# The last tile's two networks without folded weights, two evacuations moved to VectorE, and new orders of all four engines

## The chip, the cores and the metric

The kernel runs on all 8 cores of one Trainium2 chip, each with its own two sequences of a batch of 16; the cores exchange nothing. The metric is the time of one launch on the device in microseconds (us), that of the slowest core. TensorE multiplies matrices, VectorE and GpSimd work element by element, ScalarE evaluates functions and copies, SyncE issues DMAs. In rows of the profile they are PE (PEld for its weight loads), DVE, POOL, ACT and SP.

## What is computed

For x of shape (16, 512, 128), four residual blocks, each on a layer norm of x over its 128 channels:

```
x = x + hash_attention(layernorm(x))      # 16 heads of 8; scores of a head q.q, plus -10000 where hash bits differ
x = x + ffn(layernorm(x))
x = x + causal_attention(layernorm(x))    # one head of 128
x = x + ffn(layernorm(x))

def ffn(x):                               # x_prev is x one token earlier, 0 for the first
    xr = mu_r * x + (1 - mu_r) * x_prev
    xk = mu_k * x + (1 - mu_k) * x_prev
    return sigmoid(xr @ W_r.T) * (square(relu(xk @ W_k.T)) @ W_v.T)
```

The first attention gives each token and head two bits, by the signs of products with a hash vector, one as a query and one as a key; a key counts only where its bit is the query's. In the first attention keys and queries are the same projection.

## The kernel before

**Sizes.** A core holds x for two batches (b = 0, 1) of 512 tokens, as four tiles of 128 tokens each. All is float32, but for the projection of the first attention, which is split in two half-precision parts: `hi`, its rounded value, and `lo`, what is left, so that a product with a matrix of ones and zeros can lay it out by heads.

**Four queues written out by hand.** Each engine has its own order (TENSOR_ORDER, VECTOR_ORDER, SCALAR_ORDER, POOL_ORDER, lines 115 to 178), a list of steps such as `pair:4.1` or `f_k:F2.4`. Each engine works its list strictly in order; semaphores connect the steps. A step that appears in several lists is done in parts by several engines. Eight kinds of evacuations and element-wise steps (FLEX, line 104: `xt`, `relu`, `sq`, `add`, `cx`, `cq`, `cv`, `pt`) are done by whichever engine has them in its list. The eight banks of PSUM: four (0 to 3) hold scores of the first attention, two of them per `pair` step; the others (4 to 7, and 0 to 3 once the last `pair` is done) go round among the other steps in TensorE's order. A step waits until the one that had its bank before has been read (`free_bank`, line 571). A `fill` step is a product of zeros whose result nobody reads (line 721); it takes a bank too.

**Head.** Batch 0 comes in two pieces of two tiles, batch 1 in one of four (PIECES, line 261). For each piece: `pre_norm` (statistics on VectorE, the power on GpSimd), `pre_xn`, `pre_turn` (transposition by TensorE), `pre_proj` (projection; ScalarE writes `hi`, line 1033, VectorE `lo`, line 1173), `pre_sq` (squares on ScalarE), `pre_sel` (rows of heads laid out by selection; `q` 3 and all of batch 1 are fetched by DMA through memory instead). `pre_v` projects the values: VectorE reads the dot products with the hash vector (`dots`, line 1209), ScalarE copies the values (`vd`, line 1054). `pre_n2`, `pre_long`, `pre_len`, `pre_dot` and `pre_bits` make the bits and the table of values by bit, `v_aug`. `c_form` multiplies two weight matrices of the causal attention once.

**First attention.** There are 32 quads n; quad n has four heads and keys and queries of 512 scores a head. `pair:n.0` and `pair:n.1` (line 782) are products of four matmuls each of a contraction over 32 rows, for two heads each; for each ScalarE takes an exponential of 128 x 1024 (line 1061) into one of six buffers. `pv:n.0` and `pv:n.1` (line 803) multiply the exponentials of quad n with values, four matmuls (eight records) each. `pair` j waits for the exponential of j-2, the only two buffers for scores. After four quads the sums are evacuated by VectorE (`evac`, line 1235), turned by TensorE and combined (`comb` and four steps after it, lines 1249 to 1272). Eight such groups g follow; each pair of groups ends two tiles of tokens.

**The rest.** The blocks after the first attention are done for five units (REST, line 108): (batch 0, tiles 0-1), (batch 0, tiles 2-3), (batch 1, tiles 0-1), (batch 1, tile 2), (batch 1, tile 3). F1 and F2 are the two networks. For unit u of network F: `f_norm`, `f_aggr`, `f_xn` (norm, VectorE and GpSimd), `f_turn` (TensorE), `xt` (evacuation), `f_step` (x less x_prev, line 1301), `f_mix` (the two mixes, line 1308), `f_k` and `f_r` (products, lines 838 to 859), `relu`, `sq`, `f_r` on ScalarE (a tanh), `f_v` (product, and gating by VectorE, line 1316), `add`. The causal attention's steps are `c_norm` to `c_pv`; `c_xn` on GpSimd adds the bias of values. `store` sends a unit out.

The last unit has ("F1", "F2") in its fourth field. For these `f_step` and `f_mix` do nothing; the mixing is in the weights. `fold` (line 1149) makes the four matrices `w_fold` and the halved `w_vf`, and TensorE multiplies x and x_prev by two matrices each and adds them up:

```python
if N.name in u.fold:
    nc.tensor.matmul(to, w_fold[:, KA, :], xt(N, u), start=True, stop=False)
    nc.tensor.matmul(to, w_fold[:, KB, :], x_prev(N, u), start=False, stop=True)
else:
    nc.tensor.matmul(to, rest_in[:, WK:WK + P], mix_k[:, u.b, u.cols], start=True, stop=True)
```

(lines 838 to 844; `f_r` alike, lines 855 to 859.) Batch 0's first units of F1 and the causal attention are done between exponentials of batch 1; from the last `pv` on only units 1 to 4 are left, in a mixed order.

## Time and profile before

| | |
|---|---|
| median of 3 runs | 116.51 us (116.39 to 116.53) |
| the profiled execution's own time | 116.12 us |
| its span (slowest core; the eight: 113.8 to 114.3) | 114.3 us |
| busy: PE, DVE, ACT, POOL | 93%, 72%, 78%, 23% of the span |
| granted clock of TensorE, mean of a core | 0.991 to 1.000 |
| instructions of PE, DVE, ACT, POOL | 1114, 329, 152, 47 |

The span goes from the first to the last instruction of a core; the time of a run also holds what lies around it. A row of a timeline gives the start, the duration and merged instructions of one kind (x4 is four of them). The duration of an instruction goes beyond the start of its follower where the two overlap in the engine's pipeline, so that the distance between starts is what a step costs on its engine. Matmuls' ends are modelled.

### The profile page before, as it was taken

What the parts mean: (1) busy time and instruction counts of PE and PEld (TensorE: products, weight loads), DVE (VectorE), ACT (ScalarE), POOL (GpSimd) and SP (SyncE); (2) the same over time, 40 slices, a digit from 0 to 9 for tenths busy, and PEclk for the clock granted to TensorE, in tenths of its full rate; (3) what the DMA queues carried; (4) which work ended last, traced back from release to release, by engine and by line L of the source; (5) the groups of instructions that cost most, each with busy time, mean ns of one, the idle gap of its engine ahead of it and who ended that gap; (6) DMA issues with size and microseconds to landing.
All of it is one profiled execution on the core that took longest, in us unless ns stands there. A gap on an engine that the chain in (4) does not pass through costs nothing.

```text
span 114.3 us, 3214 instructions; the slowest of 8 cores (113.8 to 114.3 us)
## 1 busy us (share of the span) xinstructions
PE 106.7 (93%) x1114; PEld 61.1 (53%) x1114; DVE 82.4 (72%) x329; ACT 88.7 (78%) x152; POOL 26.6 (23%) x47
## 2 busy tenths in 40 slices
...
GB/s 63 183 141 169 213 90 8 64 165 110 195 67 9 0 0 0 6 0 0 6 0 0 9 0 0 6 0 0 0 6 0 0 3 9 0 0 0 49 137 18
DMA packets 4852, 4.93 MB, mean 43 GB/s; under 512 B 480, under 2 KB 4576, under 8 KB 4832
## 3 DMA queue, kind: packets, MB, share of 16 engines
...
## 4 chain that ended last, share of the span: by engine, by line
PE 82%; ACT 6%; DVE 3%; issue 3%; DMA 2%; POOL 1%; ACTq 0%; DVEq 0%
PE banks L815 26%; PE banks L797 15%; PE banks L902 4%; PE banks L917 4%; PE banks L828 4%; PE banks L710 4%; PE banks L866 4%; ACT e_buf L1061 4%; PE banks L844 3%; PE banks L859 3%; PE banks L721 2%; DMA x_all<-x 2%; PE banks L909 2%; PE banks L886 2%; PE banks L728 1%
## 5 line engine op out<-in xcount | busy, mean ns | idle before, releaser
L1061 ACT ACTIVATE e_buf<-banks 128x1024 f32<-128x1024 f32 x64 | 61.5, 1044 | 4.0 <-PE banks L797 3.7
L815 PE MATMUL banks<-e_buf,v_aug 128*32 128x256 f32 x512 | 35.1, 386 | 0.0
L606 POOL TENSOR_TENSOR rstd<-mean_var,minus_half 128x2 f32<-128x2 f32 (+2 forms) x18 | 12.7, 704 | 43.2 <-DVE mean_var L1093 43.1
L797 PE MATMUL banks<-rows 32*128 32x256 f16 x256 | 21.8, 273 | 0.3
L815 PEld LDWEIGHTS banks<-e_buf,v_aug 128*32 128x32 f32 x512 | 12.8, 109 | 12.3 <-issue 6.8
L797 PEld LDWEIGHTS banks<-rows 32*128 32x128 f16 x256 | 6.7, 92 | 19.1 <-ACT e_buf L1061 13.8
L613 DVE TENSOR_SCALAR xn<-x_all,mean_var,rstd 128x128 f32<-128x128 f32 x32 | 10.7, 372 | 1.2 <-POOL rstd L606 1.1
L1235 DVE COPY u_sb<-banks 128x512 f32<-128x512 f32 x8 | 5.5, 691 | 5.2 <-PE banks L815 5.1
L630 POOL TENSOR_TENSOR v_aug<-vd,v_aug 128x256 f32<-128x256 f32 x2 | 1.7, 882 | 30.4 <-DVE v_aug L1126 30.4
L1086 DVE BATCH_NORM_STATS2 stats<-x_all 128x6 f32<-128x128 f32 x32 | 7.8, 282 | 1.1 <-DMA x_all<-x 0.9
L710 PE MATMUL banks<-ident,xn 128*128 128x128 f32 x32 | 6.7, 294 | 0.3 <-DVE xn L613 0.2
L902 PE MATMUL banks<-xT_b,qb 128*128 128x128 f32 (+3 forms) x16 | 5.9, 454 | 0.2 <-ACT qb L1007 0.2
L1520 PE MATMUL banks<-warm 128*128 128x512 bf16 x11 | 4.8, 585 | 1.2 <-DVE warm L1539 1.2
L1072 ACT ACTIVATE prob<-prob,exp_bias 128x128 f32<-128x128 f32 (+3 forms) x8 | 4.5, 568 | 1.7 <-DVE exp_bias L1345 1.7
L917 PE MATMUL banks<-vb,probT 128*128 128x128 f32 x40 | 5.7, 276 | 0.0
L866 PE MATMUL banks<-w_vf,act_k 128*128 128x128 f32 x32 | 5.3, 283 | 0.0
L710 PEld LDWEIGHTS banks<-ident,xn 128*128 128x128 f32 x32 | 3.9, 144 | 2.6 <-issue 1.4
L917 PEld LDWEIGHTS banks<-vb,probT 128*128 128x128 f32 x40 | 5.1, 191 | 0.3 <-issue 0.3
L828 PE MATMUL banks<-ident,u_sb 128*128 128x128 f32 x32 | 5.1, 280 | 0.2 <-DVE u_sb L1235 0.2
L1316 DVE SCALAR_TENSOR_TENSOR gated<-gate,banks 128x256 f32<-128x256 f32 (+1 forms) x10 | 3.6, 359 | 2.2 <-PE banks L866 1.9
L721 PE MATMUL banks<-warm 128*128 128x512 bf16 x13 | 4.9, 379 | 0.0
L1013 ACT COPY probT<-banks 128x128 f32<-128x128 f32 (+3 forms) x8 | 3.3, 430 | 2.0 <-PE banks L909 2.0
...
## 6 DMA issues: line engine op xcount, KB each, us to landing
...
halves_dram<-hi SPq DMA_DIRECT2D x2, 256.0 KB, 2.4
halves_dram<-lo SPq DMA_DIRECT2D x2, 256.0 KB, 2.7
...
x_all<-x SPq DMA_DIRECT2D x1, 256.0 KB, 6.1
...
```

The source lines that it names most:

```text
L606: nc.gpsimd.tensor_tensor(rstd[:, N.i, b, tiles], mean_var[:, N.i, b, tiles, 1], minus_half[:, 0:len(ts)], ALU.pow).then_inc(N.pow_ready, 1)
L613: last = nc.vector.tensor_scalar(xn[:, N.i % 3, b, t, :], x_all[:, b, t, :], mean_var[:, N.i, b, t, 0:1], rstd[:, N.i, b, t:t + 1], ALU.su ...
L710: last = nc.tensor.transpose(to[:, n * P:(n + 1) * P], xn[:, N.i % 3, b, t, :], ident[:])
L721: nc.tensor.matmul(free_bank(pe, plan, step), warm[:, 0:P], warm[:], start=True, stop=True)
L797: last = nc.tensor.matmul(s_buf[pair][:, h, r * u.width:(r + 1) * u.width], k16[own, u.b, q, (kt0 + r) * P:(kt0 + r + 1) * P], q16[own, u. ...
L815: last = nc.tensor.matmul(to[32 * h:32 * h + 32, at * u.width:(at + 1) * u.width], v_aug[:, u.b, kt, q * HQ + h, :], e_buf[:, n % E_BUFS, ...
L828: last = nc.tensor.transpose(to[:, at:at + P], u_sb[:, g % 2, of:of + P], ident[:])
L866: last = nc.tensor.matmul(to[:, n * P:(n + 1) * P], act_k[:, u.b, t * P:(t + 1) * P], w_vf[:], start=True, stop=True)
L902: nc.tensor.matmul(to[:, 0:(t + 1) * P], qb[:, u.b, t * P:(t + 1) * P], xT_b[:, u.b, 0:(t + 1) * P], start=True, stop=True).then_inc(CA.sc ...
L917: last = nc.tensor.matmul(to[:, 0:D], probT[:, t, n * P:(n + 1) * P], vb[:, u.b, n, 1:VB], start=(n == 0), stop=(n == t))
L1061: nc.scalar.activation(e_buf[:, n % E_BUFS, 2 * pair:2 * pair + 2, :], s_buf[pair], ACT.Exp, scale=SCALE_A / SPLIT ** 2).then_inc(HA.exp_d ...
L1086: ch.inc(nc.vector.bn_stats(stats[:, N.i, b, t, 0:6], x_all[:, b, t, :]))
```

## The change

REST's last unit loses its fourth field, so that nothing is folded; `f_step` and `f_mix` of F1.4 and F2.4 enter VectorE's order. Products by `w_fold` are no longer issued; the matrices are still made, by `fold`, which moves ahead of `pre_v:1` on VectorE. Piece 2 of `pre_proj` and batch 1 of `pre_v` leave ScalarE; VectorE does `hi` and the copies of `vd` for them.

```diff
-REST = [(0, 0, 2, ()), (0, 2, 2, ()), (1, 0, 2, ()), (1, 2, 1, ()), (1, 3, 1, ("F1", "F2"))]
+REST = [(0, 0, 2, ()), (0, 2, 2, ()), (1, 0, 2, ()), (1, 2, 1, ()), (1, 3, 1, ())]
...
                 elif name == "pre_proj":
                     p, piece = step[1], PIECES[step[1]]
+                    if p == 2:
+                        continue
...
                     b = step[1]
+                    if b > 0:
+                        continue
                     for k in range(2):
                         act.wait_ge(HA.dots_ready, 2 * b + k + 1)
...
                 elif name == "pre_proj":
                     p, piece = step[1], PIECES[step[1]]
+                    if p == 2:
+                        dve.wait_ge(HA.hi_ready, p)
+                        dve.wait_ge(HA.qk_summed, p + 1)
+                        nc.vector.tensor_scalar(hi[:, piece.b, piece.cols], bank_of(plan, step)[:, 0:piece.width], b_256[:], None,
+                                                ALU.add).then_inc(HA.hi_ready, 1)
                     dve.wait_ge(HA.hi_ready, p + 1)
...
                                                 ALU.add).then_inc(HA.dots_ready, 1)
+                        if b > 0:
+                            dve.wait_ge(HA.v_ready, 2 * b + k)
+                            nc.vector.tensor_copy(vd[:, b, 2 * k:2 * k + 2, :],
+                                                  bank_of(plan, step, k)[:, 0:2 * VD].rearrange("p (t n) -> p t n", t=2)[:, :, 0:D]).then_inc(HA.v_ready, 1)
```

Steps that change engine: `xt:F1.0`, `sq:F1.0`, `relu:F1.1`, `sq:F1.1`, `xt:F1.2` and `cx:1` from VectorE to ScalarE; `cv:0` and `pt:0.0` from ScalarE to VectorE; `sq:F1.2`, `add:F1.3` and `add:F2.0` from VectorE to GpSimd, `sq:F2.3` from ScalarE to GpSimd, `add:F1.0` from GpSimd to VectorE. All four orders are written anew. TensorE's has the same 264 steps, 13 of them `fill`; its end and three pieces of the others, cut:

```diff
-pre_norm:0 pre_xn:0 pre_norm:1 pre_turn:0 pre_xn:1 pre_proj:0 pre_turn:1 pre_sel:0 pre_proj:1 fill:0 pre_v:0 pair:0.0
-pair:0.1 pre_sel:1 pre_sel:2 pre_n2:0 fill:1 pre_sel:3 pre_long:0 fill:2 pair:1.0 pair:1.1 c_form pre_turn:2 store:0
+pre_norm:0 pre_xn:0 pre_norm:1 pre_turn:0 pre_xn:1 pre_proj:0 pre_turn:1 pre_sel:0 fill:0 pre_proj:1 pair:0.0 pair:0.1
+pre_v:0 pre_sel:1 pre_n2:0 pre_sel:2 pre_sel:3 pre_long:0 pair:1.0 pair:1.1 pre_turn:2 c_form pair:2.0 fill:1 pre_len:0
...
-f_r:F1.2 f_v:F1.1 f_v:F1.2 pair:30.1 pair:31.0 pv:28.0 pv:28.1 pv:29.0 pair:31.1 pv:29.1 pv:30.0 pv:30.1 pv:31.0
+c_score:0.0 f_v:F1.2 store:1 c_score:0.1 pair:31.0 pair:31.1 pv:28.0 pv:28.1 pv:29.0 pv:29.1 pv:30.0 evac:7 pv:30.1
...
-f_v:F2.0 f_k:F2.2 f_r:F2.2 f_v:F2.1 f_r:F2.3 f_turn:F2.4 f_k:F2.3 f_v:F2.2 f_k:F2.4 f_v:F2.3 f_r:F2.4 fill:12 f_v:F2.4
+f_v:F2.1 f_turn:F2.3 f_r:F2.2 f_v:F2.2 f_turn:F2.4 f_k:F2.3 f_r:F2.3 fill:10 f_k:F2.4 f_r:F2.4 f_v:F2.3 fill:11 fill:12
+f_v:F2.4
```

```diff
-pre_norm:0 pre_xn:0 pre_norm:1 pre_turn:0 pre_xn:1 pre_proj:0 pre_turn:1 hash_sums pre_proj:1 pre_v:0 pre_norm:2
+pre_norm:0 pre_xn:0 pre_norm:1 pre_turn:0 pre_xn:1 pre_proj:0 pre_turn:1 hash_sums pre_norm:2 pre_proj:1 pre_v:0
...
-c_xn:2 f_norm:F1.3 f_norm:F1.4 f_norm:F2.0 c_norm:3 add:F1.4 c_xn:3 c_norm:4 c_xn:4 f_norm:F2.1 f_norm:F2.2 f_norm:F2.3
+f_norm:F1.3 f_norm:F1.4 f_norm:F2.0 add:F1.3 c_xn:2 add:F1.4 c_norm:3 c_xn:3 c_norm:4 f_norm:F2.1 c_xn:4 f_norm:F2.2
+f_norm:F2.3 add:F2.0 f_norm:F2.4 sq:F2.3
```

(the first of these two is the start of VectorE's order, the second the end of GpSimd's)

## Rows read from the trace of the kernel before

**Rows 1.** Table by stage, core 0: stretch, busy time (instructions) by engine, clock, DMA.

```profile
20.00:60.00 40.00, 39.72 (x537) 16.66 (x536) 22.95 (x77) 38.42 (x44) 4.89 (x7) 1.00 0.17 44
60.00:82.44 22.44, 22.41 (x291) 12.54 (x290) 19.51 (x73) 19.49 (x27) 4.39 (x7) 1.00 0.01 2
82.44:110.40 27.96, 26.72 (x183) 22.20 (x182) 25.98 (x112) 17.63 (x59) 8.45 (x15) 1.00 0.06 17
```

**Rows 2.** Chain of work that ended last: shares by engine.

```profile
PE 82%; ACT 6%; DVE 3%; issue 3%; DMA 2%; POOL 1%; ACTq 0%; DVEq 0%
```

**Rows 3.** Timeline of TensorE, attention: start us, us, line, operation.

```profile
27.04 0.39 PE L797 MATMUL banks<-rows 32*128 32x256 f16 x4
27.36 0.64 PE L815 MATMUL banks<-e_buf,v_aug 128*32 128x256 f32 x8
...
56.71 1.07 PE L815 MATMUL banks<-e_buf,v_aug 128*32 128x256 f32 x16
57.71 0.64 PE L797 MATMUL banks<-rows 32*128 32x256 f16 x8
...
67.95 0.40 PE L797 MATMUL banks<-rows 32*128 32x256 f16 x8
```

**Rows 4.** Waits: who waited, for whom, us in total, times, longest.

```profile
ACT e_buf L1061 <- PE banks L797: 3.7, 10, 1.1
```

**Rows 5.** Timeline of ScalarE, 20.7 to 23.7 us.

```profile
20.69 0.69 ACT L1033 ACTIVATE hi<-banks,b 128x512 f16<-128x512 f32 x1
21.26 1.04 ACT L1061 ACTIVATE e_buf<-banks 128x1024 f32<-128x1024 f32 x1
22.16 0.67 ACT L1054 COPY vd<-banks 128x256 f32<-128x256 f32 x2
22.68 1.08 ACT L1061 ACTIVATE e_buf<-banks 128x1024 f32<-128x1024 f32 x1
```

**Rows 6.** Issue of x's last piece and VectorE's timeline near 11 us; last, its landing (page).

```profile
4.01 0.43 SPq L1441 DMA_DIRECT2D x_all<-x  x1
...
10.42 0.48 DVE L1173 SCALAR_TENSOR_TENSOR lo<-banks,b,hi 128x256 f16<-128x256 f32 x1 [0.77 <-ACT hi L1033]
...
11.10 0.86 DVE L1086 BATCH_NORM_STATS2 stats<-x_all 128x6 f32<-128x128 f32 x4
12.00 0.40 DVE L1093 BATCH_NORM_AGGREGATE mean_var<-stats 128x2 f32<-128x9 f32 x4
...
x_all<-x SPq DMA_DIRECT2D x1, 256.0 KB, 6.1
```

**Rows 7.** Groups of instructions by line and shape: busy us, mean ns.

```profile
L990 DVE TENSOR_TENSOR x_all<-x_all,gated 128x256 f32<-128x256 f32 x5 | 2.1, 423 | 0.1
...
L980 ACT ACTIVATE act_k<-act_k 128x256 f32<-128x256 f32 x3 | 1.3, 418 | 0.1
...
L990 DVE TENSOR_TENSOR x_all<-x_all,gated 128x128 f32<-128x128 f32 x3 | 0.8, 277 | 0.1
...
L1301 DVE TENSOR_TENSOR step_x<-xT_f 128x128 f32<-128x128 f32 x2 | 0.6, 291 | 0.0
```

**Rows 8.** Timeline of TensorE, the last tile's folded products.

```profile
107.74 0.39 PE L840 MATMUL banks<-xT_f,w_fold 128*128 128x128 f32 x2
107.97 0.39 PE L841 MATMUL banks<-xT_f,w_fold 128*128 128x128 f32 x2
```

**Rows 9.** Timeline of VectorE, the mixes of one tile (128 columns).

```profile
89.42 0.35 DVE L1308 SCALAR_TENSOR_TENSOR mix_k<-step_x,weights_in,xT_f 128x128 f32<-128x128 f32 x1
89.68 0.35 DVE L1308 SCALAR_TENSOR_TENSOR mix_r<-step_x,weights_in,xT_f 128x128 f32<-128x128 f32 x1
```

**Rows 10.** Timeline of VectorE and GpSimd near 61 us.

```profile
61.20 1.01 DVE L613 TENSOR_SCALAR xn<-x_all,mean_var,rstd 128x128 f32<-128x128 f32 x2
...
61.36 0.77 POOL L990 TENSOR_TENSOR x_all<-x_all,gated 128x256 f32<-128x256 f32 x1 [1.05 <-DVE gated L1316]
...
64.29 0.60 DVE L613 TENSOR_SCALAR xn<-x_all,mean_var,rstd 128x128 f32<-128x128 f32 x2
```

More of the change, by code:

```diff
@@ new lines @@
+pre_v:0 pre_sel:1 pre_n2:0 pre_sel:2 pre_sel:3 pre_long:0 pair:1.0 pair:1.1 pre_turn:2 c_form pair:2.0 fill:1 pre_len:0
+pair:2.1 pre_v:1 pair:3.0 pair:3.1 pre_proj:2 pair:4.0 pv:0.0 pv:0.1 pair:4.1 pv:1.0 pv:1.1 evac:0 pair:5.0 pair:5.1
+pv:2.0 pv:2.1 pv:3.0 pv:3.1 pair:6.0 pair:6.1 pv:4.0 pv:4.1 pair:7.0 fill:2 pre_n2:1 evac:1 pair:7.1 pair:8.0 pv:5.0
+pv:5.1 pair:8.1 pv:6.0 pair:9.0 pv:6.1 pv:7.0 pv:7.1 pair:9.1 pair:10.0 pv:8.0 comb:0 pair:10.1 pv:8.1 pv:9.0 pv:9.1
+pair:11.0 pair:11.1 pv:10.0 comb:1 pre_long:1 pair:12.0 pv:10.1 pair:12.1 pv:11.0 evac:2 pair:13.0 pv:11.1 pair:13.1
@@ new lines @@
+pv:12.0 pair:14.0 pv:12.1 pair:14.1 comb:2 pair:15.0 evac:3 pv:13.0 pv:13.1 pair:15.1 store:0 pre_len:1 pair:16.0
+pv:14.0 pv:14.1 pair:16.1 f_turn:F1.0 pair:17.0 pv:15.0 pv:15.1 pair:17.1 pv:16.0 pv:16.1 pair:18.0 pair:18.1 pv:17.0
+pv:17.1 pair:19.0 comb:3 fill:3 pair:19.1 f_k:F1.0 f_r:F1.0 pair:20.0 pair:20.1 pv:18.0 pv:18.1 pair:21.0 f_v:F1.0
+pair:21.1 pv:19.0 pv:19.1 evac:4 pv:20.0 pair:22.0 pair:22.1 pv:20.1 pv:21.0 pair:23.0 f_turn:F1.1 comb:4 pair:23.1
+pv:21.1 pair:24.0 pv:22.0 pv:22.1 pair:24.1 evac:5 pair:25.0 pv:23.0 pv:23.1 pair:25.1 c_turn:0 f_r:F1.1 pair:26.0
@@ new lines @@
+comb:5 f_k:F1.1 c_q:0 pair:26.1 pair:27.0 pv:24.0 pv:24.1 pv:25.0 pv:25.1 pair:27.1 pair:28.0 pv:26.0 c_v:0 f_v:F1.1
+f_turn:F1.2 pair:28.1 pair:29.0 pv:26.1 pv:27.0 pv:27.1 pair:29.1 evac:6 f_k:F1.2 f_r:F1.2 pair:30.0 pair:30.1 comb:6
+c_score:0.0 f_v:F1.2 store:1 c_score:0.1 pair:31.0 pair:31.1 pv:28.0 pv:28.1 pv:29.0 pv:29.1 pv:30.0 evac:7 pv:30.1
+pv:31.0 pv:31.1 c_turn:1 c_pturn:0.0 fill:4 c_pturn:0.1 comb:7 c_q:1 c_v:1 fill:5 c_turn:2 c_pv:0.0 c_pv:0.1
+c_score:1.2 c_q:2 c_v:2 f_turn:F1.3 fill:6 fill:7 f_turn:F1.4 c_pturn:1.2 c_score:1.3 f_k:F1.3 f_r:F1.3 f_k:F1.4 fill:8
@@ new lines @@
+comb_rec:2 comb_ctx:2 pre_bits:1 f_step:F1.0 comb_add:2 evac:3 f_mix:F1.0 comb:3 relu:F1.0 comb_total:3 comb_rec:3
+comb_ctx:3 f_v:F1.0 comb_add:3 f_norm:F1.1 add:F1.0 f_aggr:F1.1 c_norm:0 evac:4 c_aggr:0 f_xn:F1.1 xt:F1.1 comb:4
+f_step:F1.1 comb_total:4 f_mix:F1.1 c_xn:0 evac:5 comb_rec:4 cx:0 comb_ctx:4 comb_add:4 comb:5 comb_total:5 comb_rec:5
+comb_ctx:5 comb_add:5 f_norm:F1.2 f_aggr:F1.2 f_xn:F1.2 cv:0 c_bias:0 f_step:F1.2 f_mix:F1.2 f_v:F1.1 add:F1.1 evac:6
+relu:F1.2 comb:6 c_score:0.0 c_norm:1 c_aggr:1 comb_total:6 c_score:0.1 comb_rec:6 f_v:F1.2 add:F1.2 c_norm:2 c_rec:0.0
```

72 lines of the change are left out of this document (26 added, 46 removed).

## The prediction, made before the changed kernel was run

> **What bounds the kernel now.** First the table by stage [rows 1]: from 20 to 82.4 us TensorE is counted busy all the time and ScalarE nearly so; from 82.44 to 110.40, after the last product of the first attention, TensorE (26.72 of 27.96 us) and VectorE (25.98 of 27.96) are both nearly full and ScalarE is not (17.63). The chain that ended last [rows 2] is 82% TensorE. So I split the time at 82.44 us: a stage in which TensorE and ScalarE hand the 64 exponentials to and fro, and a tail in which TensorE and VectorE do.
>
> A busy TensorE is not one without waits, so the timeline of it comes next [rows 3]. A `pair` step (4 products) is 0.39 us long and its follower starts after 0.32 (27.04 to 27.36); the 0.07 between them is the modelled end, and I take it off every row here. Two `pair` steps side by side then take 0.33 when nothing is waited for (67.95), since they use different rows of the array, and 0.57 when the second waits for an exponential (57.71). A run of one `pv` step takes 0.57 (27.36, 0.64 less 0.07) and a run of two 1.00 (56.71 to 57.71): 0.43 for each step and 0.14 for each run of them. The order of steps alone thus sets part of TensorE's work. In return ScalarE's exponentials waited for scores ten times, 3.7 us in all [rows 4].
>
> **The sum is made against the profiled execution** (116.12 us, of it 114.3 us of span and 1.8 us around it). The median of the runs shown is 116.51, so 0.39 us is added to whatever the profile would give; changes are carried over as they are. This kernel's time can be told from no change at about 0.2%, 0.23 us.
>
> **Part 1, orders of TensorE in the stage.** I counted runs in the two orders from the first `pair` to the last `pv` (steps without an instruction on TensorE left out). Before: 34 single `pair`, 15 double, 37 runs of `pv`. After: 30 single, 17 double, 30 runs. Pair work: 34 x 0.32 + 15 x 0.33 = 15.8 before, 30 x 0.32 + 17 x 0.33 = 15.2 after: -0.6. The `pv` runs: 7 x 0.14 = -1.0. Together -1.6 us. Two more doubles that each wait as the one at 57.71 gives back 2 x 0.24, rounded down to 0.4: **-1.2 us**. Bounds: 0, if the exponentials' own pace is the limit wherever work is saved; -3.0, if half of ScalarE's 3.7 us [rows 4] goes as well.
>
> **Part 2, second batch's high halves and value copies by VectorE.** ScalarE is rid of `hi` (20.69 to 21.26, 0.57 us) and of the two copies of `vd` (22.16 to 22.68, 0.52) [rows 5], 1.09 us. It takes over five steps of F1 (`xt:F1.0`, `sq:F1.0`, `relu:F1.1`, `sq:F1.1`, `xt:F1.2`) of 256 columns at up to 0.418 each (its square) less the 0.12 by which `hi` is longer (0.69) than the distance to the next start (0.57) [rows 5, 7], 1.5 us, and gives `cv:0` away. Its sum over the stage hardly moves. VectorE gets about 1.1 us of work and the folding ahead of `pre_v:1`, near 21 us. It is busy 22.95 of 40 us from 20 to 60 [rows 1], and its next demand is the evacuation of sums, so I cost this at nothing. The two new waits for earlier halves and copies of ScalarE are long met; what is queued behind the products of `pre_proj:2` is the folding, `pre_v:1` and `evac:0`. If the cover is gone, `evac:0` and the first sums' bank come up to 1.1 us late, in the stage's slack.
>
> **Part 3, the head.** VectorE now does `pre_norm:2` before the low halves of piece 1. The second batch of x is issued at 4.0 us and lands 6.1 us later, at 10.1; statistics of four tiles take 0.86 and their aggregates 0.40 [rows 6], with their overlap 1.2 in all, so the low halves start near 11.3 rather than 10.42. Queued behind: the dots, the selection of rows, the keys of pair 1. TensorE has `pair:0.0` and `0.1` ahead of `pre_v:0` to fill the gap, and ScalarE an exponential of 0.90 (21.26 to 22.16) [rows 5]. I cost it at 0. Ends: -0.3 (exponentials earlier) and +0.9 (nothing covers it). The fetch of rows waits for the same low halves, and its first reader comes some 10 us later.
>
> **Part 4, no folded weights in the last tile.** Each network's `f_k` and `f_r` lose one of two products; one takes 0.23 (107.74 to 107.97) [rows 8]. Four of them: -0.9 us of TensorE in the tail. VectorE gets a step and two mixes of 128 columns for each network: 0.29 for the step [rows 7] and 0.35 for each mix, less, for each of the three, the 0.09 by which a mix is longer than the distance to the next start (89.42 to 89.68 [rows 9]); 0.72 us, twice: +1.4. It loses `cx:1` (256 columns, by the add of that size 0.423 less the overlap, 0.33), and `add:F1.3` and `add:F2.0` to GpSimd (0.277 and 0.423, 0.52 after the overlap) [rows 7], and gains `pt:0.0` (0.2, by the add of 128 columns): net **+0.8** on an engine that has 1.98 us free in 27.96 [rows 1]. The last tile's own chain gains step and first mix, 0.46, against one product of 0.23, twice. So the tail lies between -0.9 (TensorE sets it, VectorE's free time takes the rest) and +0.8 (VectorE sets it). VectorE's share is the higher in what a chain through it must pass, and I take **+0.5**. The same number of `fill` products (9) stays in the tail; they are only placed differently.
>
> **Part 5, more element-wise work on GpSimd.** In the one case before, an `add` of GpSimd (61.36, 0.77 us) overlapped two `xn` of VectorE, which took 1.01 us; a pair of them alone takes 0.60 [rows 10]: 0.41 lost. The change has three more such steps in the tail (`add:F1.3`, `add:F2.0`, `sq:F2.3`); in the stage `sq:F1.2` takes the place of `add:F1.0`. Between 0 and 3 x 0.41. I take 0, as two of the three are half as wide, and keep the other end for the range. Behind `add:F1.3` on GpSimd stand `c_xn:2` and `add:F1.4`, and VectorE's `c_norm:3` waits for it; `add:F1.4` in turn no longer stands behind `c_norm:3`. I set the two against each other.
>
> The Trainium skill says, in GPSIMD Engine Reference, section 8 (Key points), that GpSimd shares its SBUF interfaces with VectorE and that they contend where VectorE runs in a two-port mode or has two SBUF inputs. The row at 61.20 agrees. By that rule mixes, steps and adds could each be held too, which is the first rival below; the sum would be 1.2 us more, 117.0.
>
> Sum: -1.2 + 0 + 0 + 0.5 = -0.7 us, 116.51 - 0.7 = **115.8 us**.
>
> **The rivals.** *Slower: VectorE is the tail's bound and shares its way to memory with GpSimd.* The tail then pays 0.8 + 3 x 0.41 = 2.0 us, out of which part 1 pays 1.2: +0.8, 117.3 us. For it: 93% busy VectorE in the tail, and two new links through GpSimd, the slowest engine for them. Against: five of six moved steps are also off VectorE in the stage, and the tail before has 1.98 us unused. It decides from the point where the tail adds more than 1.2 us. Chance 0.27.
> *No difference:* the tail takes what the stage gave (+0.8 and one held `xn`, 0.4, against 1.2): 116.5 us. Chance 0.13.
> *Larger gain:* TensorE is the bound from end to end; -1.2 and -0.9: 114.4 us. It is bound throughout by the chain's shares [rows 2]; against it stands VectorE's row of the tail. Chance 0.10.
> The change may also not do what its words say: the folded products go, but w_fold is still computed by five operations of VectorE, only earlier, in idle time. That changes no number.
>
> **How the numbers follow.** My forecast, some gain below 1.9 us, has 0.50. Faster: 0.50 + 0.10 = 0.60; same 0.13; slower 0.27. The range goes from 114.6, which leaves out the larger gain (0.10), to 117.3, the slower rival's own number, beyond which its worse half lies (some 0.10).
>
> **What would show it.** In the profile after: the last exponential and the last `pv` end 1 to 1.5 us earlier (81.3 or so, against 82.44); ScalarE's waits for scores stay below 4 us; the tail from there to the last add is 28.4 us long, against 27.9; VectorE's busy time in it rises by about 1; no row of L840, L841, L856, L857 is left, and L1308 has 20 instructions rather than 16. The prediction is wrong in its step on the stage if the last `pv` ends at 82 us or later, in that on the tail if the tail is shorter than before or longer by over 1 us, and in part 5 if `xn`, `step_x` or mix rows beside GpSimd's show durations of 0.7 us and more.

## The result, and the profile of the changed kernel

The changed kernel takes 118.74 us (median of 4 launches) against 116.47 for the kernel before beside it: ratio 1.0171, 95% interval 1.0137 to 1.0205. Three of the four took 117.78 to 118.90 us; the fourth, 123.09 us, had four cores at a lower granted clock (0.895 to 0.941), a state that some launches of any of these kernels show, and ratios and their intervals leave such launches out throughout. It is **slower by 1.7%, some 2 us**; I had forecast 115.8 us and a gain of 0.7. The profiled execution took 118.9 us, with spans of 115.1 to 117.0 us on its cores (before: 113.8 to 114.3).

First the table by stage of the changed kernel, on core 0 as in [rows 1]: stretch, busy time (instructions) of TensorE, its weight loads, VectorE, ScalarE and GpSimd, clock, DMA. The last `pv` ends at 81.92 us here, so the second and third stretch are cut there; the third ends with the last `add`.

```profile
20.00:60.00 40.00, 39.55 (x542) 17.75 (x541) 23.75 (x86) 37.71 (x44) 4.45 (x7) 1.00 0.17 44
60.00:81.92 21.92, 21.92 (x288) 12.36 (x284) 16.48 (x62) 20.31 (x29) 4.29 (x7) 1.00 0.01 2
81.92:111.98 30.06, 27.62 (x179) 21.37 (x175) 27.66 (x118) 17.68 (x58) 10.34 (x18) 1.00 0.05 15
```

The kernel before, cut in the same way (last `pv` to last `add`; the row in [rows 1] had other ends):

```profile
82.30:110.35 28.05, 26.86 (x187) 22.34 (x183) 25.98 (x112) 17.63 (x59) 8.59 (x15) 1.00 0.06 17
```

What to see: the tail is 30.06 us rather than 28.05. On all 8 cores it is 30.05 to 30.07, before 28.03 to 28.20, so this is no scatter. Eight matmul records fewer (187 to 179) did not even lower TensorE's busy time, and VectorE is busy 1.68 us more.

The stage did gain. From the exponential of `pair:1.0` to the last one it took 65.36 to 65.44 us on the cores before and 64.64 to 64.77 after. ScalarE's waits for scores, the row that answers to [rows 4]:

```profile
ACT e_buf L1065 <- PE banks L797: 3.1, 10, 0.6
```

But the last `pv` ends only 0.3 us earlier on average (81.36 to 82.88 on the cores, before 82.21 to 82.90). Of the 0.67 us that the stretch between the exponentials gained on average, 0.21 is lost behind them: from the start of the last exponential to the last `pv` it takes 2.30 us on every core, before 2.09, and the new order has eight `pv` halves behind the last `pair` where the old one has five. Another 0.15 is lost ahead of them, where the head now scatters. This is VectorE's timeline on core 0 and on core 6 of the changed kernel (rows of before in [rows 6]):

```profile
10.06 0.87 DVE L1090 BATCH_NORM_STATS2 stats<-x_all 128x6 f32<-128x128 f32 x4 [0.44 <-DMA x_all<-x]
10.97 0.40 DVE L1097 BATCH_NORM_AGGREGATE mean_var<-stats 128x2 f32<-128x9 f32 x4
11.29 0.44 DVE L1182 SCALAR_TENSOR_TENSOR lo<-banks,b,hi 128x256 f16<-128x256 f32 x1
...
11.03 0.87 DVE L1090 BATCH_NORM_STATS2 stats<-x_all 128x6 f32<-128x128 f32 x4
11.94 0.40 DVE L1097 BATCH_NORM_AGGREGATE mean_var<-stats 128x2 f32<-128x9 f32 x4
12.26 0.44 DVE L1182 SCALAR_TENSOR_TENSOR lo<-banks,b,hi 128x256 f16<-128x256 f32 x1
```

The low halves start at 11.29 us (I had written 11.3), on core 6 at 12.26 and on core 7 at 12.25. The first exponential of `pair:1.0` then starts between 14.43 and 15.83 us, 15.12 in the mean (before 14.74 to 15.38, 14.97 in the mean).

The chain that ended last, shares by engine, to be set beside [rows 2]:

```profile
PE 56%; ACT 14%; DVE 11%; issue 6%; DMA 5%; SPq 3%; DVEq 0%
```

It is no longer 82% TensorE. The "DMA 5%, SPq 3%" are the head's: the chain now starts with SyncE's first loads and then waits for x's last piece, which lands at 10.10 us, ahead of the statistics and the low halves. This is its row in the chain (start, duration):

```profile
3.99 6.11 DMA x_all<-x
```

The chain of before leaves x after its first piece; in the new order the landing of the last one sets when the head goes on. A further loss of this execution's slowest core is its end: on core 3 the five stores of SP's queue look like this,

```profile
106.51 8.11 SPq L1494 DMA_DIRECT2D out<-x_all  x5
```

so the last issue ends at 114.62, 2.5 us after the last `add` (112.12); before, it ended 0.36 us after it on every core. Seven of the changed kernel's eight cores have such a long last issue, of 1.36 to 2.47 us; core 3 has the longest. From the last `add` to the end of the span core 3 takes 4.9 us, the others 3.3 to 4.0, those of the kernel before 3.2 to 4.0.

So the loss has two places: the tail (+2.0), and the end (0.3 on average, 0.9 on the slowest core); and half of the stage's gain is gone again by the last `pv`, through the head's scatter and the eight `pv` halves.

### The profile page after: what moved, and what is told of

It is laid out like the page before. It is cut to its first block, busy times and chain, and to the rows that moved or that the text cites. A ratio compares the mean times of both kernels' runs of the same rounds, so it can differ in the third digit from the quotient of the medians.

```text
span 117.0 us, 3209 instructions; the slowest of 8 cores (115.1 to 117.0 us)
## 1 busy us (share of the span) xinstructions
PE 106.2 (91%) x1106; PEld 60.8 (52%) x1106; DVE 82.1 (70%) x332; ACT 89.0 (76%) x152; POOL 27.9 (24%) x50
## 3 DMA queue, kind: packets, MB, share of 16 engines
HBM read 2.84 MB, written 1.84 MB: 40 GB/s over the span
## 4 chain that ended last, share of the span: by engine, by line
PE 56%; ACT 14%; DVE 11%; issue 6%; DMA 5%; SPq 3%; DVEq 0%
PE banks L815 18%; PE banks L797 11%; ACT e_buf L1065 10%; DMA x_all<-x 5%; PE banks L844 4%; PE banks L902 3%; PE banks L828 3%; PE banks L917 3%; PE banks L859 3%; PE banks L909 2%; PE banks L710 2%; DVE stats L1090 2%; PE banks L866 2%; PE banks L721 2%; DVE x_all L990 1%
## 5 line engine op out<-in xcount | busy, mean ns | idle before, releaser
L815 PE MATMUL banks<-e_buf,v_aug 128*32 128x256 f32 x512 | 33.8, 385 | 0.2
L797 PE MATMUL banks<-rows 32*128 32x256 f16 x256 | 21.2, 273 | 0.4
L815 PEld LDWEIGHTS banks<-e_buf,v_aug 128*32 128x32 f32 x512 | 13.7, 109 | 12.4 <-issue 6.4
L613 DVE TENSOR_SCALAR xn<-x_all,mean_var,rstd 128x128 f32<-128x128 f32 x32 | 10.1, 351 | 2.3 <-POOL rstd L606 2.3
L1262 DVE SCALAR_TENSOR_TENSOR w_sel<-banks,hq 128x16 f32<-128x16 f32 x16 | 2.1, 170 | 12.5 <-PE banks L828 12.4
L844 PE MATMUL banks<-mix_k,rest_in 128*128 128x256 f32 (+1 forms) x20 | 5.7, 365 | 0.3 <-DVE mix_k L1321 0.3
L1533 PE MATMUL banks<-warm 128*128 128x512 bf16 x11 | 4.4, 539 | 1.2 <-DVE warm L1552 1.2
L859 PE MATMUL banks<-rest_in,mix_r 128*128 128x128 f32 x32 | 5.4, 281 | 0.0
```

What stands on the lines that cost most here:

```text
L613: last = nc.vector.tensor_scalar(xn[:, N.i % 3, b, t, :], x_all[:, b, t, :], mean_var[:, N.i, b, t, 0:1], rstd[:, N.i, b, t:t + 1], ALU.su ...
L797: last = nc.tensor.matmul(s_buf[pair][:, h, r * u.width:(r + 1) * u.width], k16[own, u.b, q, (kt0 + r) * P:(kt0 + r + 1) * P], q16[own, u. ...
L815: last = nc.tensor.matmul(to[32 * h:32 * h + 32, at * u.width:(at + 1) * u.width], v_aug[:, u.b, kt, q * HQ + h, :], e_buf[:, n % E_BUFS, ...
L859: last = nc.tensor.matmul(tile, mix_r[:, u.b, u.cols][:, at], rest_in[:, WR:WR + P], start=True, stop=True)
```

## The experiments

Steps are named as in the order lists. "Tail" is the time from the last `pv` (without the 0.07 us of its modelled end) to the last `add`, on core 0 where it is given with two decimals. Nothing of the computation is left out in any of these kernels.

**1 to 4: stage or tail, orders or folding.**

```
e1: every order of after up to pv:31.1 / evac:7 / pair:31.1, of before behind it;
    REST keeps ("F1", "F2")
e2: the reverse, REST without them
e3: after,   REST[-1]: (1, 3, 1, ())  ->  (1, 3, 1, ("F1", "F2"))
e4: before,  REST[-1]: ("F1", "F2")  ->  (), VECTOR_ORDER: f_step:F1.4 behind f_step:F1.3,
    f_mix:F1.4 behind f_mix:F1.3, f_step:F2.4 f_mix:F2.4 behind add:F2.0
```

> The new orders up to the last pv run, and behind it the old orders of the tail with the folded weights of the last tile (both networks) and no step added on GpSimd there. Nothing of the computation is left out. Theory A (the loss sits in the tail: 1.96 us on every core, and the stage itself gained 0.6): about 116.0 us, that is 0.4 to 0.7 under the kernel before, with a tail of 28.1 us. Theory B (the tail only pays for what the new stage leaves behind, eight pv halves behind the last pair, late combines): the tail stays near 29.5 to 30 and the time near 118. Theory C (the loss is outside, in stores and instruction fetches): time near 117 with a tail of 28.1.

Measured: 115.99 us against 116.41 (ratio 0.997, 0.9949 to 0.9990), tail 28.28 (28.25 to 28.29 on all cores). Theory A holds. This kernel is the only one faster than both, if only by 0.3%.

> The old orders up to the last pv run (copies of the second batch by VectorE kept out, as in the kernel before), and behind it the new orders of the tail, unfolded. Theory A (the loss sits in the tail's own orders and in the two networks of the last tile): tail 30.0, time 118.4. Theory B (inherited from the stage): tail 28.1 to 28.6, time 116.5 to 117.

Measured: 118.13 us (1.0159, 1.0133 to 1.0184), tail 29.99. Theory A again: the tail costs 2 us whatever stands ahead of it.

> The changed kernel with one edit: the last tile's two networks use the folded weights again (no step and mix of VectorE, a second matmul of TensorE in their place). If the missing fold is the cause, the tail is back at 28.1 to 28.5 and the time near 116.9. If the orders of the tail are the cause (the step and mix of F2.0 ahead of the last tile's c_xn on VectorE, c_score:3.2 ahead of its turn on TensorE), most of the 1.96 stays: tail 29.3 to 29.8, time 118.0 to 118.5.

Measured: 118.13 us (1.0155, 1.0132 to 1.0179), tail 30.27. With the folded weights back, the new tail is not shorter but 0.2 us longer. The missing fold is not the whole cause, since the new orders alone lose as much. VectorE's timeline of e3, core 0, has two waits of over half a microsecond in the tail, neither of which the changed kernel has:

```profile
92.13 0.29 DVE L1329 SCALAR_TENSOR_TENSOR gated<-gate,banks 128x128 f32<-128x128 f32 x1 [0.54 <-ACT gate L1071]
...
111.09 0.29 DVE L1329 SCALAR_TENSOR_TENSOR gated<-gate,banks 128x128 f32<-128x128 f32 x1 [0.98 <-PE banks L866]
```

VectorE has 1.07 us less to do than in the changed kernel (and TensorE eight records more) and stands for TensorE and ScalarE instead.

> The kernel before with one edit: the last tile's two networks get their step and mix of VectorE in place of the folded weights, placed right behind those of the tile before. If the missing fold is the cause: tail 29.6 to 30, time near 118. If the orders are: tail 28.3 to 28.8, time 116.7 to 117.1 (my sum for this part had been +0.5, between -0.9 and +0.8).

Measured: 119.72 us (1.0258, 1.0211 to 1.0306), tail 30.10. Two of its six launches took 118.2 us, among them the profiled one, to which the tail belongs; the other four took 119.7 to 120.2, with a core or two at 117.3 to 118.4 us where the rest had 115.6 to 116.6; why these were late no profile shows. So unfolding alone, in the old orders, costs 2 us of tail too: the losses of e3 and e4 are both as large as the whole, and don't add. VectorE's timeline of e4, core 0, shows why its tail is longer than those of e7, e9 and e15 below:

```profile
89.10 0.28 DVE L1303 TENSOR_TENSOR step_x<-xT_f 128x128 f32<-128x128 f32 x1
90.16 0.29 DVE L1303 TENSOR_TENSOR step_x<-xT_f 128x128 f32<-128x128 f32 x1 [0.77 <-ACT xT_f L975]
...
108.85 0.29 DVE L1303 TENSOR_TENSOR step_x<-xT_f 128x128 f32<-128x128 f32 x1 [0.51 <-ACT xT_f L975]
```

VectorE stands 0.77 and 0.51 us at a step whose input has not come out of ScalarE, with the work of other tiles queued behind it. These places were mine.

**5: is the last tile late in the queues?** In the changed kernel `c_turn:4` runs 1.76 us later after the last `pv` than before, behind work of tiles 2 and 3.

```
VECTOR: c_rec:1.3 f_step:F2.0 c_aggr:4 f_mix:F2.0 c_rec:2.0 c_pv:1.3 c_xn:4
     -> c_rec:1.3 c_aggr:4 c_rec:2.0 c_pv:1.3 c_xn:4 f_step:F2.0 f_mix:F2.0
TENSOR: f_k:F2.0 c_score:3.2 moved behind c_turn:4 c_pv:2.1 c_q:4 c_v:4
SCALAR: cx:4 cq:4 moved ahead of relu:F2.0
```

> The changed kernel, with the last tile's steps ahead of the others in three queues: on VectorE c_xn:4 ahead of the step and mix of F2.0, on TensorE c_turn:4, c_q:4 and c_v:4 ahead of f_k:F2.0 and c_score:3.2, on ScalarE cx:4 and cq:4 ahead of relu:F2.0. Theory Q (the order puts the last tile's chain behind work of other tiles: c_turn:4 is 1.76 us late against the kernel before): the tail falls from 30.06 to 28.9 to 29.2, time near 117.5. Theory U (the chain is longer by its own operations, step and mixes): the tail stays within 0.3 of 30.06 and the time at 118.2 to 118.6.

Measured: 119.47 us (1.0199, 1.0144 to 1.0254), tail 30.99. Both theories miss: it is 0.9 us **worse**. VectorE's timeline, core 0:

```profile
96.59 0.35 DVE L614 TENSOR_SCALAR xn<-x_all,mean_var,rstd 128x128 f32<-128x128 f32 x1 [0.36 <-POOL rstd L607]
...
100.02 0.56 DVE L1351 CUSTOM_DVE_ANT_0 prob<-banks,causal_bf 128x384 f32<-128x384 f32 x1 [0.83 <-PE banks L903]
```

The last tile's `xn` comes earlier, but VectorE now waits 0.36 us for it and 0.83 us for the scores of tile 3, which TensorE had put behind. My theory of lateness falls: the waits that the earlier place brought VectorE (3.30 us idle in the tail rather than 2.40) cost as much as the tail grew.

**6: the steps on GpSimd.**

```
POOL: without add:F1.3, add:F2.0, sq:F2.3; VECTOR: add:F1.3 ahead of c_norm:3,
add:F2.0 ahead of f_v:F2.1; SCALAR: sq:F2.3 behind relu:F2.3
```

> The changed kernel, with the three steps that it had put on GpSimd in the tail put back: the adds of F1.3 and F2.0 on VectorE, the squares of F2.3 on ScalarE. Theory P (GpSimd's latency and its use beside VectorE's operations cost): tail 29.3 to 29.8. Theory N (as in my prediction, nothing: the three steps had cover): tail 29.9 to 30.3.

Measured: 118.74 us (1.0170, 1.0115 to 1.0225), tail 30.50, VectorE busy 28.31 us in it rather than 27.66. Both theories miss: with the adds on GpSimd the tail was 0.45 us shorter. This is no clean price of two adds, though: 0.38 of the 0.65 us is one mix of VectorE, at 89.83 us, which takes 0.73 us here beside an add of GpSimd (`c_xn`, 89.67, 0.74 us) and 0.35 in the changed kernel.

**7, 9, 15: the cost of unfolding where VectorE need not wait.**

```
e7:  before, only F2 unfolded: f_step:F2.4 f_mix:F2.4 behind add:F2.1
e9:  before, only F1 unfolded: f_step:F1.4 f_mix:F1.4 behind c_score:2.0;
     TENSOR: f_k:F1.3 f_r:F1.3 f_k:F1.4 f_v:F1.3 f_r:F1.4
e15: both
```

> The kernel before, with only the second network of the last tile unfolded, its step and mix of VectorE put two steps later than in the run with both unfolded (behind add:F2.1, where its input has come out of ScalarE). If the cost of that run (2.0 us) is waiting in VectorE's queue (0.77 and 0.51 us for xT_f): tail 28.4 to 28.8, time 116.7 to 117.0. If the longer chain itself costs it (step, mix, matmul): tail 29.0 or more, time 117.4 or more.

> The kernel before, with only the first network of the last tile unfolded, its step and mix on VectorE one step later than in the run with both (behind c_score:2.0), and f_r:F1.3 ahead of f_k:F1.4 on TensorE. Theory V (in the tail VectorE has 2.1 us of idle time left in 28 and cannot use it, so its added 0.72 of step and mix is added to the tail, as 0.73 gave 0.65 to 0.8 with the second network): tail 28.7 to 28.9, time 116.9 to 117.4 beside a kernel before of 116.4 to 117.1. Rival (the long cost of the run with both, 2.0, came mostly from this network's place in the chain): tail 29.3 or more. Rival (TensorE's 3 to 4 fewer operations pay for it): tail 28.0 to 28.3.

> The kernel before, both networks of the last tile unfolded, with the later places of their steps that were tried one at a time (tails 28.87 and 28.78 against 28.1). If the two costs add, since both are VectorE's own time in a tail where it is full: tail 29.5 to 29.7, VectorE's busy time in it 27.4, time 117.9 to 118.2 beside a kernel before of 116.4. If the wait of 0.77 and 0.51 us in the run with the early places was the larger part of its 2.0: tail 29.0 or less.

Measured, each beside its own runs of the kernel before (117.08, 116.88 and 116.42): e7 117.52 us (1.0031, 1.0002 to 1.0061), e9 117.64 (1.0057, 1.0022 to 1.0093), e15 117.75 (1.0119, 1.0079 to 1.0160). The tails, from their rows in the table of stretches (columns as above), e7, e9 and e15 in this order:

```profile
82.58:111.47 28.89, 26.56 (x180) 21.94 (x179) 26.71 (x115) 17.53 (x59) 8.58 (x15) 1.00 0.06 17
```

```profile
82.55:111.42 28.87, 26.83 (x183) 21.98 (x179) 26.85 (x115) 17.67 (x59) 8.59 (x15) 1.00 0.06 16
```

```profile
82.32:112.02 29.70, 26.84 (x179) 21.58 (x175) 27.59 (x118) 17.55 (x59) 8.58 (x15) 1.00 0.05 17
```

VectorE gets 0.73, 0.87 and 1.61 us more to do, the tail gets 0.84, 0.82 and 1.65 us longer: one for one, and the two add. The tail of e7 is at the upper edge of the expectation's first half (its time, 117.52, lies in the second half's band, beside a kernel before that took 117.08 rather than 116.4); the tails of e9 and e15 came out as theory V and the sum had it, their times some 0.2 us outside the bands. TensorE's 4 or 8 fewer matmul records give nothing back.

**16, 17: taking work off VectorE in the best kernel.** The same theory, from the other side.

```
e16: e1, with add:F1.3 and add:F2.0 in POOL_ORDER (ahead of c_norm:3; last), c_norm:3 of
     VECTOR_ORDER behind c_rec:1.2 c_rec:1.3
e17: e16, with add:F2.1 in POOL_ORDER too
```

> The mixed kernel (new stage, old tail, folded; 115.99 us) with the adds of F1.3 and F2.0 on GpSimd, as in the changed kernel, c_norm:3 put behind the two reciprocals. In the changed kernel the two adds on GpSimd were worth 0.45 of the tail. Theory V (VectorE's own time is the tail): VectorE 0.6 to 0.7 less busy, tail 27.7 to 27.9, time 115.5 to 115.8. Rival (the chain of the last tile's operations bounds the folded tail; VectorE's idle time only grows): tail 28.2 to 28.4, time 115.9 to 116.2.

> The same with the add of F2.1 on GpSimd too. That add lies behind the last tile's own xn, where VectorE still waits 0.17 and 0.27 us for others: nothing to gain by theory V (same tail as with two, within 0.1). If GpSimd's longer add (0.72 against 0.42 us) holds up VectorE's rows beside it: tail 0.1 to 0.3 longer.

Measured: e16 117.30 us (1.0067, 1.0044 to 1.0091), e17 117.37 (1.0074, 1.0052 to 1.0097), both tails 29.50. For e16 both sides miss: 1.2 us longer than e1. GpSimd's timeline and then VectorE's in e16, core 0, at the first add:

```profile
91.85 0.70 POOL L607 TENSOR_TENSOR rstd<-mean_var,minus_half 128x2 f32<-128x2 f32 x1 [4.03 <-DVE mean_var L1098]
92.52 0.46 POOL L991 TENSOR_TENSOR x_all<-x_all,gated 128x128 f32<-128x128 f32 x1
...
93.01 0.29 DVE L1091 BATCH_NORM_STATS2 stats<-x_all 128x6 f32<-128x128 f32 x1 [1.14 <-POOL x_all L991]
```

An add of 0.25 us on VectorE turned into a wait of 1.14 us: GpSimd had an `rstd` of 0.70 us ahead of it, then its own 0.46. In the changed kernel the same add cost a wait of 0.17 us, for its orders leave other work in between. The second add (GpSimd, then VectorE) met a mix:

```profile
106.34 0.77 POOL L991 TENSOR_TENSOR x_all<-x_all,gated 128x256 f32<-128x256 f32 x1
...
106.18 0.35 DVE L1322 SCALAR_TENSOR_TENSOR mix_k<-step_x,weights_in,xT_f 128x128 f32<-128x128 f32 x1
106.44 0.82 DVE L1322 SCALAR_TENSOR_TENSOR mix_r<-step_x,weights_in,xT_f 128x128 f32<-128x128 f32 x1
```

The mix of 0.35 us took 0.82 beside it, and so VectorE, rid of two adds worth 0.5 us, was still busy 26.14 us (26.22 in e1). e17's third add changes nothing in the tail, as expected, though VectorE's busy time falls to 25.71. So the theory's other side is not shown: in neither kernel did taking work off VectorE shorten the tail.

**8, 10: the head.**

```
e8:  e1, VECTOR_ORDER: pre_norm:2 pre_proj:1 pre_v:0 -> pre_proj:1 pre_v:0 pre_norm:2
e10: e1, with the orders of before up to pair:1.1 / pre_bits:0 in all queues, less fill:1, fill:2 behind
```

> The mixed kernel (new stage, old tail, folded; 115.99 us) with VectorE's first steps as in the kernel before: pre_norm:2 behind pre_proj:1 and pre_v:0. If VectorE's wait for x's last piece is what makes single cores late at the head (last pv 83.01 on core 6 against 81.26 on core 1), then the slowest core ends earlier: last pv within 81.2 to 82.2 on all, time 115.3 to 115.6. If the scatter comes from the landing of the weights: no change, 115.9 to 116.1; if the order of pre_norm:2 is needed by the new stage: slower, 116.3.

> The mixed kernel (new stage, old tail, folded) with the old head in all queues up to pair:1.1, so that TensorE's and VectorE's steps fit each other again, and without two warming matmuls behind it. If the new head costs the slowest core (pair:1.0's first exp 14.4 to 15.8 against 14.7 to 15.4): last pv 81.6 to 82.2 on all cores, time 115.5 to 115.8. If the new head is free or gains: 115.9 to 116.3. If TensorE's clock falls as in the run with VectorE's head alone moved back (clock 0.96, 4 us): 118 or more.

Measured: e8 **121.28 us** (1.0398, 1.0325 to 1.0472), outside all three of its outcomes. TensorE's timeline of e8, core 0, its table of stretches, and the middle stretch on core 7:

```profile
15.88 0.27 PE L761 MATMUL banks<-ident,n_longest 128*16 128x128 f32 x1 [1.84 <-DVE n_longest L1201]
```

```profile
12.00:16.00 4.00, 2.11 (x14) 1.29 (x13) 2.81 (x16) 2.71 (x6) 1.79 (x3) 1.00 0.45 137
16.00:24.00 8.00, 7.53 (x47) 5.00 (x47) 6.58 (x24) 5.51 (x6) 0.00 (x0) 0.57 0.12 29
24.00:28.00 4.00, 4.00 (x61) 1.70 (x64) 3.42 (x11) 3.48 (x5) 0.00 (x0) 1.00 0.47 163
...
16.00:24.00 8.00, 6.47 (x64) 3.90 (x68) 7.54 (x31) 5.87 (x7) 0.17 (x1) 1.00 0.15 35
```

In the new order of TensorE `pre_v:0` stands behind `pair:0.1`; VectorE, put back to the old order, waited for it ahead of x's statistics, so these, the `xn` that follow from them and `n_longest` behind those all came late, and TensorE was busy only 2.11 of 4 us. Then its granted clock was 0.57 on average over 8 us, so for most of them the lower of its two levels, 1.2 GHz rather than 2.4. The Trainium skill says in TensorE: Matmul & The Clock Gate, section "What's actually happening", that the slow state is the default and activity releases it. The trace agrees: 1.00 from 12 to 16 us, where TensorE had little work, 0.57 in the stretch behind it, and 1.00 again from 24 us. But core 7, with the same wait of 1.84 us (it ended at 16.88 there), kept 1.00, so such a wait does not always bring the lower clock. The last `pv` ended 4.2 us later than in e1 on core 0: the first exponential of `pair:1.0` started 1.85 us later, and from there to `pair:5.0` it took 10.94 us rather than 8.62; on core 7 that stretch took 8.90. e8 says nothing about its question, because one queue was moved without its partner.

e10 moves all queues: 117.06 us against 116.88 beside it (1.0014, 0.9976 to 1.0052), last `pv` at 82.29 to 82.84; that lies in none of its outcomes. Cores agree better than in e1 (81.26 to 83.01), but the seam costs: from the start of the exponential of `pair:1.1` to that of `pair:2.0` it takes 1.35 us, in e1 0.90. The one of `pair:2.0` starts at 16.79 us in the mean of the cores both in e1 and in the kernel before, but from 16.13 to 17.76 in e1 and from 16.56 to 17.19 before. In e1 the new head thus costs nothing on average and 0.6 us on the slowest core.

**11 to 14: what made the stage's gain.**

```
e11: before, TENSOR_ORDER behind pair:1.1: the pair and pv halves in the order of after among
     themselves, all other steps in their old places between them
e12: e1, the copies of hi (piece 2) and vd (batch 1) by ScalarE between pair:3.1 and pair:4.1 again
e13: before, these copies by VectorE
e14: e13's code, orders of after up to pair:5.1, then those of before
```

> The kernel before with one edit: in the stage (behind pair:1.1, up to the last pv), TensorE's pair and pv halves stand in the changed kernel's order among themselves (30 single and 17 double pair runs, 30 pv runs); all other steps and the other three queues are as before. If the gain of the stage comes from fewer switches between pair and pv on TensorE, as my prediction's part 1 had it: stage from 67.0 to 66.3 or less, time 115.2 to 116.0. If it comes from where VectorE's and ScalarE's steps stand beside them: no gain, 116.3 to 116.6, or a loss where the combine steps now wait.

Measured: 127.03 us. In the profiled execution, 123.24 us, every core ran at a clock of 0.98 or more; in the seven others some ran at 0.94 to 0.96. Table of stretches, `pair:1.0` to the last `pv`, first before and then e11:

```profile
14.86:82.30 67.44, 67.10 (x866) 32.22 (x862) 47.25 (x170) 62.89 (x76) 9.14 (x13) 1.00 0.12 31
```

```profile
15.68:88.91 73.23, 66.99 (x866) 32.79 (x862) 47.65 (x170) 63.27 (x76) 10.18 (x14) 1.00 0.12 29
```

and, for comparison, the changed kernel:

```profile
14.86:81.92 67.06, 66.42 (x864) 33.21 (x863) 44.95 (x166) 62.83 (x77) 8.74 (x13) 1.00 0.12 31
```

The order of `pair` and `pv` halves that I had counted, put alone into the old kernel, makes the stage 5.8 us **longer**. TensorE's busy time hardly falls (0.1 us); it waits for exponentials, which it did not do in the stage of either kernel:

```profile
PE banks L799 <- ACT e_buf L1063: 5.8, 11, 1.2
```

The expectation's words on this kernel do not hold, however. With the other steps left in their old places its order has 20 single and 17 double runs of `pair`, two of three and one of four, and 32 runs of `pv`. The runs of three and four are in neither kernel. In them the third `pair` waits for the exponential of the first, and the waits at their third and fourth steps (`pair:8.0`, `pair:20.0`, `pair:20.1`, `pair:31.1`) make 3.4 of the 5.8 us. So e11 has fewer runs than the changed kernel and is slower by far: fewer runs do not by themselves save time. It does not say what the changed kernel's own runs are worth.

> The mixed kernel (new stage, old tail, folded) with the copies of the second batch's high halves and values back on ScalarE, between pair:3.1 and pair:4.1 as before. If ScalarE sets the pace of the early stage: its 3 copies (about 0.4 us each) come back as time, 116.5 to 117.0. If, as my prediction's part 2 had it, they are worth nothing since the 0.4 us each lie in ScalarE's waits for TensorE: 115.9 to 116.2.

Measured: 120.52 us (1.0298, 1.0249 to 1.0348); both sides miss. On core 0, whose granted clock was 1.000 in the profiled execution (124.15 us), `pair:1.0` to `pair:5.0` takes 10.51 us rather than 8.62, and the rest the same (56.15 against 56.14): +1.89 us. ScalarE's timeline there:

```profile
21.14 1.04 ACT L1062 ACTIVATE e_buf<-banks 128x1024 f32<-128x1024 f32 x1
23.23 0.65 ACT L1055 COPY vd<-banks 128x256 f32<-128x256 f32 x2 [1.06 <-DVE dots L1210]
23.76 1.04 ACT L1062 ACTIVATE e_buf<-banks 128x1024 f32<-128x1024 f32 x1
```

The copies wait 1.06 us for `dots`, which the new order of VectorE has behind the folding (21.96 to 23.01), and the exponentials stand behind the copies. So more than half of the 1.89 us is not the copies' own time but their tie to VectorE's queue. On the five cores in which TensorE's clock was below 1.000 (core 7: 0.944 in the mean, the others 0.977 to 0.986) the span was 117.5 to 122.3 us, on the three with 1.000 114.9 to 115.4; so the rest of the time goes with the clock.

> The kernel before with one part of the change: the copies of the second batch's high halves and values by VectorE in place of ScalarE, all other orders as before (folded). In the new stage this part was worth 1.89 us between the exps of pair:1.0 and pair:5.0 (8.62 against 10.51 us on core 0). Theory S (three ScalarE operations taken out from between the exps give their time back, in the old orders too): that stretch falls from 9.78 to 8.6 to 9.0 and the time to 115.2 to 115.7. Theory T (my prediction's part 2: they lie in waits for TensorE): 9.7 to 9.8, time 116.3 to 116.5. Theory D (VectorE's copies come later and hold pre_v's bank, TensorE waits): the stretch 10 or more, time 117.

Measured: 116.62 us against 116.42 (1.0021, 1.0003 to 1.0040); the stretch is 9.80 us, before 9.78. Theory T holds: alone, the copies on VectorE gain nothing. ScalarE does four exponentials in a row and then waits, 0.78 us for the low halves, which VectorE now starts at 22.81 us behind its copies (before at 21.42), and 0.54 for TensorE:

```profile
19.04 3.77 ACT L1067 ACTIVATE e_buf<-banks 128x1024 f32<-128x1024 f32 x4 [0.15 <-PE banks L799]
23.59 0.69 ACT L1043 ACTIVATE qk_sq<-banks,b 128x512 f32<-128x512 f32 x1 [0.78 <-DVE lo L1184]
24.82 1.94 ACT L1067 ACTIVATE e_buf<-banks 128x1024 f32<-128x1024 f32 x2 [0.54 <-PE banks L799]
```

> The changed kernel's orders and copies up to pair:5.1, then the old orders to the end, folded. From the exp of pair:5.0 on the old orders took 55.58 us and the new ones 56.14 on core 0; up to there the new ones were 1.16 faster. If both are parts that can be put together: 115.3 to 115.6, with a first stretch of 8.6 and a later one of 55.6. If the old later part needs what the old first part had done ahead (pv 2 and 3, high halves and values early): later part 56.5 or more, time 116.3 or more.

Measured: 116.69 us (1.0042, 1.0013 to 1.0072). Up to `pair:5.0` 8.63 us, from there to the last exponential 57.23 (old 55.58, new 56.14). The second outcome: what is ahead at `pair:5.0` is given back later. That it is work put off, `pv:2` and `pv:3` above all, is my reading; no run shows it apart.

## Why the prediction was wrong

The forecast was -0.7 us and the measured change +2.3, 3 us apart. By the profiles 1.5 us of this are the tail (+2.0 where I had +0.5), 0.9 the stage (-0.3 at the last `pv` where I had -1.2), and the rest, 0.3 us on average and 0.9 on the slowest core, the end behind the last `add`, for which the sum had no term.

**Part 1, orders in the stage (-1.2 us): four times too much.** From exponential to exponential the stage did get shorter by 0.6 to 0.7 us, and TensorE's busy time from `pair:1.0` to the last `pv` fell by 0.7 (67.10 to 66.42), but only 0.3 to 0.4 were left at the last `pv`. The count itself has a slip: by its own rule the kernel before has 36 runs of `pv`, not 37, which takes 0.14 us off the forecast saving. That fewer runs need not save anything is shown by e11, and what I called the lower bound, 0, was no bound: an order put in alone can lose far more than it saves. Which part of the joint orders made the 0.7 us stays open; the sign was right, the reason is not shown.

**Part 2, copies (0):** right for the copies alone (e13: +0.2), wrong as a term of this change. In the new orders they are needed: back on ScalarE they cost 1.9 us on a core at full clock (e12).

**Part 3, head (0):** inside the range given (-0.3 to +0.9), but no longer covered: the chain goes through x's last piece and the low halves behind it. The first exponential of `pair:1.0` starts 0.15 us later in the mean and 0.45 later on the latest core; in e1 `pair:2.0` starts at the same time in the mean and 0.6 us later on the latest core.

**Part 4, no folded weights (+0.5, between -0.9 and +0.8): this step failed, and with it the sign.** The end of the range that took TensorE for the limit is out: 8 fewer matmul records bought nothing in e4 and e15, nor 4 in e7 and e9. The other end, +0.8, was VectorE's, and two things were wrong in its price. Its own time rose by 1.68 us, not 0.8: e15 measures 1.61 for the two networks alone (I had 1.4), the adds given to GpSimd take off some 0.5 by their rows [rows 7], `cx:1` against `pt:0.0` 0.1, and the rest, some 0.7, came with the tail's new orders, for e2, which has them behind the old stage, is busy nearly as long (27.55); I have not taken it apart. And the 1.98 us "unused" in [rows 1] were not there to be used by this work. Set side by side, VectorE's idle time in the tail:

| kernel | tail | VectorE busy | idle |
|---|---|---|---|
| before | 28.05 | 25.98 | 2.07 |
| e1, new stage, old tail | 28.28 | 26.22 | 2.06 |
| e7, F2 unfolded | 28.89 | 26.71 | 2.18 |
| e9, F1 unfolded | 28.87 | 26.85 | 2.02 |
| e15, both, late places | 29.70 | 27.59 | 2.11 |
| e4, both, early places | 30.10 | 27.41 | 2.69 |
| after | 30.06 | 27.66 | 2.40 |
| e2, old stage, new tail | 29.99 | 27.55 | 2.44 |
| e6, after, adds on VectorE | 30.50 | 28.31 | 2.19 |
| e5, after, last tile first | 30.99 | 27.69 | 3.30 |
| e3, after, folded | 30.27 | 26.59 | 3.68 |
| e16, e1, adds on GpSimd | 29.50 | 26.14 | 3.36 |
| e17, e16 and a third add | 29.50 | 25.71 | 3.79 |

No order went below 2.0 us idle, whatever VectorE had to do. In the old orders the tail grew by VectorE's added work, one for one (e7, e9, e15), and early places added waits (e4). The reverse is not shown: with less work on VectorE the tail stayed (e3 against the changed kernel, with eight records more on TensorE) or grew (e16, e17 against e1), and its idle time took the difference. Nor is VectorE alone the limit. The chain that ended last spends 25.8 us of the tail on TensorE and 1.3 on VectorE in the kernel before, 15.7 and 8.3 in e15, 18.8 and 6.8 in the changed kernel and 19.2 and 5.6 in e3 (core 0, its rows added up). Both engines are nearly full, and the steps and mixes put VectorE into a chain that had been nearly all TensorE's. The step that failed is thus the cost of +0.5 for the unfolded networks in a tail with 1.98 us to spare: the tail took 2.0 us more. Unfolding alone brings 1.65 of that in the old orders (e15), the new orders alone bring 2.2 with the fold kept (e3), and the two do not add.

**Part 5, GpSimd (0, up to +1.2):** 0 was right for the changed kernel's tail, but by where its steps happen to fall. There the 15 `xn` on core 0 take 344 ns in the mean, in e1 336: 0.12 us in all, and no row of `xn`, step or mix reaches 0.7 us. Where such a step of GpSimd does meet one of VectorE's, the 0.4 us that I had taken for each is what it costs: the mixes of 0.35 us took 0.82 in e16 and 0.73 in e6. The Trainium skill says in GPSIMD Engine Reference, section 8 (Key points), that GpSimd contends with instructions of VectorE in a two-port mode or with two SBUF inputs; these two rows agree, a mix reading `step_x` and `xT_f`. In the stage the kernel before has three rows held so (0.96 and 0.76 us for an `xn` of 0.34, at 49.69 and 61.46, and 0.76 for a product of 0.29 at 45.72), the changed kernel one (0.66 for an `xn`, at 70.59), so that the change took some 1.2 us of this off VectorE there. GpSimd also costs by the hand-over, 0.17 us here and 1.14 in e16. I had set the two waits at `add:F1.3` and `add:F1.4` against each other, which was near enough for the changed kernel.

The slower rival (117.3 us, 0.27) had the place right, the tail, and its tail of +2.0 was the measured one; but that agreement is luck. It had 0.8 for VectorE's own time, which rose by 1.68, and 1.2 for contention, which the changed kernel's tail does not show; and it let part 1 pay back 1.2 where 0.3 came at the last `pv`.

**Left open.** The new tail is 0.4 us longer than e15's with GpSimd's help, and 2 us longer than e1's with the fold kept (e3); which of its orders does that was not tried one by one. A last issue of a store of over 0.5 us was seen in the changed kernel, e2, e3, e4, e5, e7 and e15 on two to eight cores each, and in none with the old tail and the fold kept; but e6 and e9, unfolded too, have 0.33 us on every core. What makes it long was not tried.
